# An attention and expert kernel: VectorE's maximum and TensorE's value product change places in the attention body

**Trace summary.** One profiled execution on the slowest core, in us unless ns is written; L12 is line 12 of the kernel. 1 busy time (PEld: TensorE's weight loads), 2 busy tenths in 40 slices (PEclk: granted clock), 3 DMA queues, 4 the chain that ended last, 5 costly groups with the idle time before them and its releaser, 6 DMA issues. The chain is left out here.

```text
span 548.5 us, 12556 instructions
## 1 busy us (share of the span) xinstructions
PE 486.7 (89%) x2889; PEld 320.8 (58%) x2890; DVE 281.7 (51%) x933; ACT 301.0 (55%) x947; POOL 264.8 (48%) x276
## 2 busy tenths in 40 slices
PE   8998799999989998307999999999999999999981
PEld 4665587777777776203655556566565555655550
DVE  0481589989999998852333333333333333333330
ACT  3455899989989989202434444444444444444430
POOL 7000237888888888760243443434343434334342
PEclk9799999999999999857999999999999999999997
DMA  8910034354354452243889988879899887888872
GB/s 243 356 57 1 11 134 140 122 180 164 113 184 139 145 172 95 90 163 67 129 117 152 131 138 125 136 123 134 134 151 137 127 131 133 124 135 138 133 110 26
DMA packets 158909, 71.85 MB, mean 131 GB/s; under 512 B 127852, under 2 KB 152097, under 8 KB 158881
## 3 DMA queue, kind: packets, MB, share of 16 engines
q1 hardware_dynamic: 134785, 52.66, 42.7%
q0 software_dynamic: 13296, 18.23, 19.2%
q10 hardware_dynamic: 10800, 0.63, 1.6%
HBM read 18.93 MB, written 24.63 MB: 79 GB/s over the span
## 5 line engine op out<-in xcount | busy, mean ns | idle before, releaser
L932 PE MATMUL ps<-w_hi,a_hi 128*128 x568 | 185.9, 327 | 23.7 <-DMA a_hi<-expert_rows 18.4
L504 POOL DMA_INDIRECT out<-x,note x71 | 110.9, 1562 | 187.5 <-DMA out<-x,note 80.5
L933 PE MATMUL ps<-w_lo,a_hi 128*128 x568 | 185.8, 327 | 0.0
L934 PE MATMUL ps<-w_hi,a_hi 128*128 x568 | 185.7, 327 | 0.0
L851 DVE SCALAR_TENSOR_TENSOR stage<-ps,stage 128x512 f32<-128x512 f32 x71 | 49.1, 691 | 141.1 <-PE ps L934 133.0
L614 ACT ACTIVATE stage<-stage 128x512 f16<-128x512 f32 x71 | 44.7, 630 | 99.2 <-DVE stage L851 99.2
L932 PEld LDWEIGHTS ps<-w_hi,a_hi 128*128 128x128 f16 x568 | 55.7, 98 | 65.5 <-issue 30.6
L943 PE MATMUL ps<-b_all,pT 128*128 128x264 f32 (+1 forms) x320 | 79.0, 394 | 13.2 <-DVE logit L766 11.5
L565 ACT ACTIVATE prob<-ps,bias 128x77 f32<-128x77 f32 x256 | 79.6, 357 | 11.4 <-DVE bias L788 11.2
L611 ACT ACTIVATE stage<-ps 128x512 f32<-128x512 f32 x71 | 42.4, 597 | 76.8 <-PE ps L934 70.1
L934 PEld LDWEIGHTS ps<-w_hi,a_hi 128*128 128x128 f16 x568 | 55.7, 98 | 37.0 <-issue 0.8
(11 more groups left out here) (166 smaller groups left out, 577.1 us busy)
## 6 DMA issues: line engine op xcount, KB each, us to landing
stage<-in_L_ffn_w_kernel SPq DMA_DIRECT2D x16, 512.0 KB, 3.8
x<-in_x SPq DMA_DIRECT2D x4, 1024.0 KB, 9.9
stage<-in_L_ffn_wo_kernel SPq DMA_DIRECT2D x8, 512.0 KB, 3.3
out<-x SPq DMA_DIRECT2D x32, 128.0 KB
expert_rows<-pad SPq DMA_DIRECT2D x11, 136.0 KB, 6.7
a_hi<-expert_rows SPq DMA_TRANSPOSE x71, 3.8
note<-expert_rows ACTq DMA_DIRECT2D x71, 1.0 KB, 2.8
a_hi<-stage SPq DMA_TRANSPOSE x71
```

The lines of the kernel that those rows point to most:

```text
L504: nc.gpsimd.indirect_dma_start(out[:, :], bass.IndirectOffsetOnAxis(ap=note_u[:, sl, 1:2], axis=0), yo[:, sl, :], None, compute_op=ALU.add ...
L932: mm(dst, hi, w_hi_, start=first, stop=False)
L933: mm(dst, hi, w_lo_, start=False, stop=False)
L934: return mm(dst, lo, w_hi_, start=False, stop=final)
```

**Old kernel.**

| what | value |
|---|---|
| median of three runs (lowest, highest) | 551.79 us (548.89, 556.55) |
| the profiled execution's own time | 550.26 us |
| its span in the profile | 548.5 us |
| mean granted TensorE clock | 0.962 of full speed |
| busy: TensorE, VectorE, ScalarE, GpSimd | 486.7, 281.7, 301.0, 264.8 us |
| value product: first and last matmul begin at | 63.9 and 226.1 us |
| TensorE idle before the value product, released by the logit (L766) | 11.5 us |
| ScalarE idle before the exponentials, released by the bias (L788) | 11.2 us |

**Task.**

```python
def _L0_xattn_ref(x, context, Wq, Wk, Wv, Wo, bo):      # 8 heads, each 64 wide
    q, k, v = x @ Wq, context @ Wk, context @ Wv         # then split into heads
    attn = softmax(einsum('bhsd,bhld->bhsl', q, k) * 64 ** -0.5)
    return einsum('bhsl,bhld->bhsd', attn, v) @ Wo + bo  # heads joined before Wo

def _L0_ffn_ref(x, gate_kernel, w0_kernel, w1_kernel, wo_kernel):
    gate_logits = x @ gate_kernel                        # 8 experts
    w, idx = top_k(gate_logits, 2); weights = softmax(w) placed at idx
    mult = silu(x @ w0_kernel[n]) * (x @ w1_kernel[n])   # for each expert n, 256 to 512
    return sum over n of weights[n] * (mult @ wo_kernel[n])

x = x + _L0_xattn_ref(_layernorm(x), ctx_768, ...)
x = x + _L0_ffn_ref(_layernorm(x), ...)
```

**Change tried.** On VectorE the maximum, `gx` and the bias of tile i+1 move ahead of x1, logit and statistics of tile i-2. On TensorE the value product of tile i-2 moves from the head of the body to behind the scores of tile i+1 and the ranks, and the ranks move behind the scores too. No operation is added, removed or resized.

```diff
--- before.py
+++ after.py
@@ -758,6 +758,15 @@
                     need(dve, s["pr_ready"], t - 1)
                     v.reciprocal(rtot[:, sl, :], tot[:, sl, :]).then_inc(s["rtot_ready"], 1)
 
+                if live(1):
+                    t, sl = i + 1, (q + 1) % 2
+                    scores = ps[:, BS + 2 * sl:BS + 2 * sl + 2, 0:HALF].rearrange("p b (h l) -> p b h l", l=L)
+                    dve.wait_ge(s["scores_ready"], t + 1)
+                    v.tensor_reduce(top[:, sl, :].rearrange("p (b h) -> p b h", b=2), scores, AX.X, ALU.max).then_inc(s["max_ready"], 1)
+                    v.tensor_scalar(gx[:, (q + 1) % 4, :], ps[:, BS + 2 * sl + 1, HALF:HALF + E], std1[:, bass.ds(t, 1)], None, ALU.mult).then_inc(s["gx_ready"], 1)
+                    dve.wait_ge(s["max_ready"], t + 1)
+                    need(dve, s["e_ready"], t - 1)
+                    v.tensor_scalar(bias[:, sl, :], top[:, sl, :], -SCALE / SA, None, ALU.mult).then_inc(s["bias_ready"], 1)
                 if live(-2):
                     t, n, wp = i - 2, q % 2, (q - 2) // 2 % 2
                     dve.wait_ge(s["y_ready"], t + 1)
@@ -777,15 +786,6 @@
                     dve.wait_ge(s["x1_ready"], t + 1)
                     dve.sem_inc(s["issued_dve"], 1)
                     v.bn_stats(stats2[:, sl, :], one(x, t)).then_inc(s["st_ready"], 1)
-                if live(1):
-                    t, sl = i + 1, (q + 1) % 2
-                    scores = ps[:, BS + 2 * sl:BS + 2 * sl + 2, 0:HALF].rearrange("p b (h l) -> p b h l", l=L)
-                    dve.wait_ge(s["scores_ready"], t + 1)
-                    v.tensor_reduce(top[:, sl, :].rearrange("p (b h) -> p b h", b=2), scores, AX.X, ALU.max).then_inc(s["max_ready"], 1)
-                    v.tensor_scalar(gx[:, (q + 1) % 4, :], ps[:, BS + 2 * sl + 1, HALF:HALF + E], std1[:, bass.ds(t, 1)], None, ALU.mult).then_inc(s["gx_ready"], 1)
-                    dve.wait_ge(s["max_ready"], t + 1)
-                    need(dve, s["e_ready"], t - 1)
-                    v.tensor_scalar(bias[:, sl, :], top[:, sl, :], -SCALE / SA, None, ALU.mult).then_inc(s["bias_ready"], 1)
                 if live(-2):
                     t, sl, wp, n = i - 2, q % 2, (q - 2) // 2 % 2, q % 2
                     dve.wait_ge(s["st_ready"], t + 1)
@@ -934,25 +934,6 @@
                 return mm(dst, lo, w_hi_, start=False, stop=final)
 
             def body(i, q, live, pair, part):
-                if live(-2):
-                    t, sl = i - 2, q % 2
-                    pe.wait_ge(s["pT_copied"], t + 1)
-                    need(pe, s["logit_ready"], t)
-                    b = t // TPB
-                    for c in range(KL):
-                        last = mm(ps[:, BY, 0:DX], pT[:, sl, c * P:(c + 1) * P], b_all[:, bass.ds(b, 1), c, :].rearrange("p a n -> p (a n)"),
-                                  start=(c == 0), stop=(c == KL - 1))
-                    last.then_inc(s["y_ready"], 1)
-                if pair(5):
-                    w, wp = pair(5)
-                    pe.wait_ge(s["mask_ready"], w + 1)
-                    if live(2):
-                        pe.wait_ge(s["xlo_ready"], i + 3)
-                    rank = ps[:, BX, 0:3 * E]
-                    mm(rank[:, 0:2 * E], ones[:, :], mask[:, wp, 0:2, :].rearrange("p n e -> p (n e)"), start=True, stop=False)
-                    mm(rank[:, 0:2 * E], before[:, :], mask[:, wp, 1:3, :].rearrange("p n e -> p (n e)"), start=False, stop=True)
-                    mm(rank[:, 2 * E:3 * E], ones[:, :], mask[:, wp, 1, :], start=True, stop=False)
-                    mm(rank[:, 2 * E:3 * E], ones[:, :], mask[:, wp, 2, :], start=False, stop=True).then_inc(s["rank_ready"], 1)
                 if live(-1):
                     t, sl = i - 1, (q + 1) % 2
                     pe.wait_ge(s["pr_ready"], t + 1)
@@ -975,6 +956,25 @@
                                 a_hi[:, bass.ds(b, 1), k, cols].rearrange("p a n -> p (a n)"),
                                 a_lo[:, bass.ds(b, 1), k, cols].rearrange("p a n -> p (a n)"), k == 0, k == KD - 1)
                     last.then_inc(s["scores_ready"], 1)
+                if pair(5):
+                    w, wp = pair(5)
+                    pe.wait_ge(s["mask_ready"], w + 1)
+                    if live(2):
+                        pe.wait_ge(s["xlo_ready"], i + 3)
+                    rank = ps[:, BX, 0:3 * E]
+                    mm(rank[:, 0:2 * E], ones[:, :], mask[:, wp, 0:2, :].rearrange("p n e -> p (n e)"), start=True, stop=False)
+                    mm(rank[:, 0:2 * E], before[:, :], mask[:, wp, 1:3, :].rearrange("p n e -> p (n e)"), start=False, stop=True)
+                    mm(rank[:, 2 * E:3 * E], ones[:, :], mask[:, wp, 1, :], start=True, stop=False)
+                    mm(rank[:, 2 * E:3 * E], ones[:, :], mask[:, wp, 2, :], start=False, stop=True).then_inc(s["rank_ready"], 1)
+                if live(-2):
+                    t, sl = i - 2, q % 2
+                    pe.wait_ge(s["pT_copied"], t + 1)
+                    need(pe, s["logit_ready"], t)
+                    b = t // TPB
+                    for c in range(KL):
+                        last = mm(ps[:, BY, 0:DX], pT[:, sl, c * P:(c + 1) * P], b_all[:, bass.ds(b, 1), c, :].rearrange("p a n -> p (a n)"),
+                                  start=(c == 0), stop=(c == KL - 1))
+                    last.then_inc(s["y_ready"], 1)
                 if live(3):
                     t, sl = i + 3, (q + 1) % 2
                     pe.wait_ge(s["xn_ready"], t + 1)
```

**Effect.** The kernel now needs 2.5% more time.

| what | before | after |
|---|---|---|
| median us (lowest, highest) | 551.26 (548.89, 556.55) | 564.06 (562.12, 569.69) |
| ratio with its 95% interval | | 1.0248 [1.0193, 1.0303] |
| span of the profiled execution, its own time | 548.5, 550.26 | 562.9, 564.58 |
| attention: first x1 to last x1 begins | 67.93 to 226.57: 158.6 | 69.10 to 241.21: 172.1 |
| two tiles in the steady loop | 10.58 | 11.70 |

A forecast was written before the change was run, and what follows sets the result against it. The bound was a ring through value product, VectorE, GpSimd and transposes: 4.75 + 4.75 + 1.6 = 11.1 us for two tiles against 10.1. About 15 pairs at 1.0 us more are 15 us: 567 us, between 555 and 582.

The forecast's parts named there:

- What the change aims at: Attention stage: TensorE's wait for VectorE's logit, 11.5 us in all, and ScalarE's wait for the bias, 11.2 us.
- The ring: Attention loop, value product through VectorE and GpSimd back to TensorE's transposes: 11.1 us for two tiles, against 10.1 before.
- VectorE's even body from its first operation, ve, to the reciprocal: Stretch on VectorE in even bodies, behind x1: 2.80 us.
- the normalization with its hand-offs: Reciprocal 0.20 us and GpSimd's normalization 1.22, with hand-offs some 1.5 to 1.6 us, before the probability transposes can begin.
- transposes to the product's end: TensorE's body up to the value product's end, some 4.75 us after its start: 4.94 less input transposes, an estimate.
- value product to x1: Hand-off from TensorE's value product to VectorE's x1: no time of its own in the 11.1 us sum.
- x1 to ve: VectorE's stretch from x1 to the even body's first operation: 2.91 us before; maximum, gx and bias, about 0.96, leave.
- The base line: Two tiles of the attention loop before the change: 10.1 us, from 63.9 to 226.1 us for 32 tiles.
- The number of pairs: How often the attention loop pays the longer ring: about 15 pairs at 1.0 us more, 15 us.
- The gap at base: TensorE's input transposes in odd bodies wait for base, made by VectorE behind x1; said to lie alongside the ring.
- The way to the other side: VectorE catches up, the late product opens no wait, the 11.5 us logit wait goes: 541 us; over 2% faster 0.09.

**Why the prediction was right in the outcome, and where its sizes were off.**

**The main cause.** The change costs 12.8 us (551.26 to 564.06, ratio 1.0248 [1.0193, 1.0303]) because the value product, moved to the end of TensorE's body, became a link of a ring that repeats every two tiles: product, VectorE's x1 (the sum of product and input), its long even body, the reciprocal, GpSimd's normalization, TensorE's probability transposes, scores, product. Before, the product stood at the head of the body and GpSimd worked beside it; now TensorE waits for GpSimd (13.3 us in all). With GpSimd's operation cut to one head of eight (1.22 us to 0.31, seven heads left unnormalized) and the bias already freed, the kernel took 554.1 us, against 562.8 with the full operation, TensorE's wait for GpSimd in the steady pairs went from 5.5 us to nothing, and the attention stage took 158.2 us, as long as the original's 158.6. By time 0.6% remained (1.0058 [1.0017, 1.0100]), and its place is open. The same cut was not made in the original kernel; there TensorE waited for GpSimd once, 3.0 us, ahead of the first value product.

**What the change aims at.** The prediction named TensorE's wait for the logit (11.5 us) and ScalarE's for the bias (11.2 us). They fell to 0.4 and 4.3 us, so the change did what it was made for, and its price lay elsewhere.

**The ring.** The prediction summed it from rows of the old trace to 11.1 us for two tiles, 1.0 more than before. Measured over ten pairs it is 11.70 against 10.58, 1.12 more. Three links, read in one pair, were right to a tenth: VectorE's even body from its first operation, ve, to the reciprocal 2.81 us (2.80 predicted), the normalization with its hand-offs 1.56 (1.5 to 1.6), transposes to the product's end 4.76 (4.75).

**The link that was mis-sized: value product to x1.** The prediction let x1 begin as the product ends. It began 0.49 us later, because VectorE stood in the bias: moved to the place right behind the reciprocal, the bias meets the normalization that the same reciprocal releases, and took 1.30 us where it has 0.16 of work. With the bias's source in PSUM it took 0.16 us again beside the same 1.23 us normalization. The attention stage of the profiled executions shrank from 172.1 to 168.0 us, but the second of these was the fastest of its six, and the medians, 562.8 and 564.1 us, are not apart beyond noise. The Trainium skill (SBUF — State Buffer, section Who interferes with whom) says that a VectorE operation in a mode with both SBUF ports and a GpSimd operation take one shared port pair, and the later one waits to the end of the earlier. In even bodies the trace agrees: the bias begins some 0.6 us behind the normalization and ends 0.02 us behind its end. In odd bodies, the ones that cost here, it does not show that order: the bias is recorded 0.04 us ahead of the normalization and was held all the same, to 0.04 us behind its end. That the bias was in such a mode is argued from its release by PSUM, not read from the trace.

Likewise x1 to ve was 2.36 us in the pair read here where 1.95 were implied, with 0.40 of waiting for ScalarE's copy of the transposed input.

**The base line.** The 10.1 us of before were 63.9 to 226.1 us divided by 16 pairs. That count is off: from the start of the first of 32 products to the start of the last, at 224.07 us, are 31 steps, which makes 10.3 us for two. The first pairs, at 9.3 us (63.89 to 73.18), pull this mean down too; in the steady loop two tiles took 10.58. Both levels were about half a microsecond low, and the difference, which makes the forecast, came out nearly right because these errors cancel: that was luck. The number of pairs was off as well: 1.12 us on 15 of them would be 16.8 us. The stage grew by 13.5, of which 11.1 lie in the ten steady pairs.

**The gap at base.** The prediction put TensorE's new wait for base (14.5 us) beside the ring, not on it. With VectorE's rank operations, the last of which makes base, moved ahead of x1 that wait fell to 9.2 us and the time stayed at 565.7 us; the wait for GpSimd grew by 6.6. With the short normalization 10.9 us of it remained at 554.1 us. Both agree with the forecast in the main; a kernel with none of that wait was not tried. The gap is not wholly beside the ring, though: the 0.40 us above came through it, as that copy waited for input transposes that had waited 1.27 us for base.

**The way to the other side.** 541 us was given for the case that the late product opens no wait. It opened one in each pair: in the ten steady pairs TensorE waited ten times for GpSimd (5.6 us) and eleven times for base (13.2 us).

**The halves.** Neither is harmless alone: with TensorE's part alone the kernel took 574.8 us, with VectorE's part alone 589.1. VectorE with the maximum first needs the scores first; TensorE with the product last needs x1 last. Together they undo much of each other's harm, and still not all. An order with the product ahead of the scores but VectorE's maximum ahead of x1 took 581.3 us, against my expectation of 546 to 555: I had followed the ring through the product and missed that x1 stands in order behind the maximum.

**What to carry to other kernels.**

When a step moves within one engine's loop body, write down for its old and its new place what the consumer does next, and add up the ring back to the step itself over as many bodies as the pattern repeats: a wait that disappears is only worth what the longest ring loses. Look also at what used to run beside the step, since work that was hidden at no cost (here GpSimd's 1.22 us) becomes part of the path when its cover is moved away. And where an operation is moved to just behind the release of another engine's work, check whether the two meet.

**What the runs showed of the hardware.**

A VectorE operation on 128x8 numbers in SBUF was held to 1.30 us by a GpSimd operation of 1.22 us on data in SBUF (with its source in PSUM it took 0.16 us beside the same operation), and the profile counts that as VectorE's busy time: the group went from 6.3 to 26.7 us in 32 calls. A high busy share can thus be a wait in disguise; the sign is the spread of durations of a single shape, 158 to 1312 ns.

With the value product between the probability transposes and the scores, and VectorE's maximum ahead of x1, TensorE's granted clock did not stay at full speed in the attention stage. Busy times of the engines in three stretches of that kernel, with the granted clock, the DMA share and GB/s at the end of each line:

```profile
168.00:174.00 6.00, 4.93 (x31) 3.76 (x31) 4.37 (x14) 5.12 (x22) 5.12 (x5) 1.00 0.49 168
174.00:180.00 6.00, 4.71 (x17) 3.70 (x18) 5.09 (x31) 4.37 (x20) 3.86 (x7) 0.72 0.35 132
180.00:186.00 6.00, 4.97 (x31) 3.89 (x30) 3.78 (x12) 3.62 (x19) 3.98 (x4) 1.00 0.55 179
```

The mean of 0.72 is a stretch partly at the lower level, 1.2 GHz. A value product there took 3.93 us instead of 2.49, right behind 1.71 us in which TensorE had waited for base. In the changed kernel the granted clock was 1.00 from 64 to 240 us, as in the kernel before from 70 to 225, so its own loss does not come from the clock.
